# Graph network kernel: ScalarE scales the one-hot matrices ahead of the gathered rows

## The chip, the cores and the metric

The kernel runs on one core of a Trainium2 chip. A time is the device time of one execution in microseconds (us). The engines are TensorE (PE; its weight loads are listed as PEld), VectorE (DVE), ScalarE (ACT), GpSimd (POOL) and SyncE (SP), which here only starts DMAs. They run side by side, each its own list of instructions in order, and meet through semaphores: an instruction waits until a counter has reached a value, and what stands behind it on its engine waits with it.

## The reference

Two graph layers run over 12,500 nodes and 212,500 edges, the edges sorted by destination. The first is an equivariant attention layer, the second a convolution over the edges. The change lies in the second:

```python
hid = jax.nn.silu(edge_scalars @ fc_w1 * _inv(R))
w = hid @ fc_w2 * _inv(FC_HID)
w1, w2, w3, w4, w5 = jnp.split(w, [64, 128, 160, 192], axis=-1)
es, ev = h_s[edge_src], h_v[edge_src]
e0, e1 = edge_attr[:, :1], edge_attr[:, 1:4]
m_s1 = w1 * es * e0
m_s2 = w4 * jnp.einsum('eci,ei->ec', ev, e1) * _inv(3)
m_v1 = (w2 * es)[:, :, None] * e1[:, None, :]
m_v2 = w3[:, :, None] * ev * e0[:, :, None]
m_v3 = w5[:, :, None] * jnp.cross(ev, e1[:, None, :]) * _inv(2)
...
agg_s = jax.ops.segment_sum(mid_s, edge_dst, num_segments=n) * inv_nn
agg_v = jax.ops.segment_sum(mid_v, edge_dst, num_segments=n) * inv_nn
```

For each edge, 160 values of its source node are fetched (64 scalars and 32 vectors of 3), multiplied by 224 learned weights of that edge and by its four edge numbers (e0 and the direction e1), and summed into its destination node.

## The kernel before

The program is a row of phases. The convolution is the function `phase_conv`. Edges come in tiles of 128; a step treats `T` = 8 tiles as `PAIR_ITER` = 4 pairs, and there are 232 steps (`PAIR_ITERS`). The loop body is written out for `BODY` = 8 steps, so that the loop makes 29 turns. In each step:

- SP loads the records of four pairs four steps ahead: the edge scalars, the two end nodes and the four edge numbers (`conv_pair`).
- POOL gathers the source rows by indirect DMA two steps ahead (`conv_src`, plane 0 of the buffer).
- PE multiplies the edge scalars by the first weight (`net_map`, L1486); ACT applies silu to the result (`hidden`, L1542); PE makes the 224 edge weights of a pair (`edge_weights`, L1493 and L1494).
- DVE builds for each tile a 128 x 128 matrix of zeros and ones that says which edge goes to which node of the block (`one_hots`, L1583 to L1589, tile `conv_onehot`).
- ACT makes three scaled copies of each one-hot matrix, one for each component of the direction (`scale_onehots`, L1551, 24 instructions a step, tile `conv_scaled`), and one scaled copy of each source row (`scale_sources`, L1558, 8 instructions a step, plane 1 of `conv_src`).
- DVE forms the dot product of vector and direction once a step (`dots`, L1595 to L1602) and the products of weights and sources once a pair (`products`, L1613 to L1623).
- PE sums the products of a pair into the nodes with the one-hot and scaled matrices as the moving and the products as the other operand (`aggregate`, L1506 to L1515), and DVE adds the sums to what is carried from pair to pair (`accumulate`, L1633).

Nothing schedules at run time: each engine's order is the order in which its block is written, and the waits are written by hand. In step `it` (counted from 0; g is the pair, n its place in the step) the orders are:

- DVE: products(n=1), one_hots(it+1), accumulate(n=0), products(n=2), accumulate(n=1), products(n=3), accumulate(n=2), dots(it+1), products(n=0 of it+1), accumulate(n=3).
- PE: net_map(it+1), then for each n the edge weights of the next pair followed by the aggregate of this one.
- ACT: hidden(it+1), scale_sources(it+1), scale_onehots(it+1).

The waits that the argument below needs: products of a step wait for all 8 scaled sources of that step (`src0_done`), for its dots and for its edge weights (`w_done`); edge weights wait for the products of the pair before (`prod_done`); aggregate waits for the one-hots and for all 24 scaled ones of the step (`soh_done`); scale_onehots waits for one_hots (`oh_done`); scale_sources waits for the gathered rows (`src_landed`). Ahead of the loop, for step 0, ACT already runs hidden, scale_onehots, scale_sources in this order.

The later text calls the start of the first products of a step (n=0, the L1613 behind L1602) the step's mark.

Of the kernel before, what the change touches and what calls it, by code (L numbers as in the profile page):

```python
# [1357 lines left out]
def phase_conv(nc, x_table, record, step_tile, step_block, step_base, w1, agg):  # L1358
# [7 lines left out]
    with ExitStack() as ctx:  # L1366
# [31 lines left out]
        def turn_of(i, j):  # L1398

            return i * (BODY // SLOTS) + j // SLOTS  # L1400

        with nc.Block() as block:

            @block.sync
            def _(sp):
# [16 lines left out]
                def load(it, q):  # L1422
                    _, ts = nc.values_load_multi_w_load_instructions(
                        tiles_sb[0:1, bass.ds(PAIR_ITER * it, PAIR_ITER)], (mybir.EngineType.SP,), min_val=0, max_val=PAIRS - 1)
                    for n in range(PAIR_ITER):
                        sp.dma_start(pair[q][:, n, :], record[bass.ds(ts[n], 1), :, :].rearrange("a p c -> (a p) c"))\
                            .then_inc(rec_landed[q], 16)
# [3 lines left out]
                with sp.Fori(0, PAIR_ITERS // BODY) as i:  # L1431
                    for j in range(BODY):
                        it, q = BODY * i + j, j % SLOTS
                        hold(sp, sp_passed, (x_done, it + 1), (soh_done, it + 1), (src0_done, it + 1), (dot_done, it + 1),
                             (src_landed[q], 16 * T * (turn_of(i, j) + 1)))
                        load(it + SLOTS, q)
                        _, bs = nc.values_load_multi_w_load_instructions(
                            blocks_sb[0:1, bass.ds(PAIR_ITER * it, PAIR_ITER)], (mybir.EngineType.SP,), min_val=0, max_val=BLOCKS + RING - 1)
                        for n in range(PAIR_ITER):
                            g = PAIR_ITER * it + n  # L1440

                            hold(sp, sp_passed, (stored[n], 16 * (it + 1)))
                            hold(sp, sp_passed, (acc_done, 4 + 2 * (g + 1)))
                            sp.dma_start(rows[bass.ds(bs[n], 1), :, :].rearrange("a p f -> (a p) f"), acc[n][:, :])\
                                .then_inc(stored[n], 16)
# [89 lines left out]
            @block.scalar  # L1535
            def _(act):
                s = nc.scalar
                s.preload_act_table_set(SILU_TABLES)

                def hidden(it, h):  # L1540
                    act.wait_ge(x_done, it + 1)
                    s.activation(hid[h][:, :], banks[:, BX, :], ACT.Silu).then_inc(hid_done, 1)  # L1542

                def scale_onehots(it, q):
                    h = q % 2
                    act.wait_ge(oh_done, it + 1)
                    if not isinstance(it, int):
                        act.wait_ge(agg_done, 2 + 2 * PAIR_ITER * (it - 1))
                    for u in range(T):
                        for d in range(D):  # L1550
                            last = s.activation(scaled[h][:, u, d, :], onehot[h][:, u, :], ACT.Copy,  # L1551
                                                scale=geo[q][:, u // 2, u % 2, PLANE_AT[d]:PLANE_AT[d] + 1])
                    last.then_inc(soh_done, 1)

                def scale_sources(it, q, turn):
                    act.wait_ge(src_landed[q], 16 * T * (turn + 1))
                    for u in range(T):
                        last = s.activation(src[q][:, u, 1, 0:FEAT], src[q][:, u, 0, 0:FEAT], ACT.Copy,  # L1558
                                            scale=geo[q][:, u // 2, u % 2, 0:1])
                    last.then_inc(src0_done, 1)  # L1560

                hidden(0, 0)
                scale_onehots(0, 0)
                scale_sources(0, 0, 0)
                with act.Fori(0, PAIR_ITERS // BODY) as i:
                    for j in range(BODY):
                        it, h, coming = BODY * i + j, j % 2, (j + 1) % SLOTS
                        hidden(it + 1, 1 - h)
                        scale_sources(it + 1, coming, turn_of(i, j + 1))
                        scale_onehots(it + 1, coming)  # L1570

            @block.vector
            def _(dve):
# [383 lines left out]
```

## Time and profile before

| | us |
|---|---|
| median of 3 runs (11798.2 to 11808.1) | 11802.28 |
| the profiled execution | 11802.28 |
| its span, first to last instruction | 11800.4 |
| PE / DVE / ACT / POOL busy in the span | 8661.9 / 8296.5 / 5993.0 / 6408.1 |
| stretch of the convolution's steps | 8208 to 11340 |

The phases can be told apart in the 40 slices of the page: the attention layer's edges up to slice 19, its sums up to slice 24, the node phases up to slice 27, the convolution from slice 28 to 38, and a last node phase. In the rows, "busy" is time in which an engine ran an instruction; a bracket at a row's end gives the idle time of that engine just before it and what ended that. PEclk is TensorE's granted clock as a share of 2.4 GHz, so that 0.50 is 1.2 GHz. The chain that ended last is followed back by the page only through the last node phase, so that the convolution has to be read from its own stretch.

### The profile page before, as it was taken

What the parts mean: (1) busy time and instruction counts of PE and PEld (TensorE: products, weight loads), DVE (VectorE), ACT (ScalarE), POOL (GpSimd) and SP (SyncE); (2) the same over time, 40 slices, a digit from 0 to 9 for tenths busy, and PEclk for the clock granted to TensorE, in tenths of its full rate; (3) what the DMA queues carried; (4) which work ended last, traced back from release to release, by engine and by line L of the source; (5) the groups of instructions that cost most, each with busy time, mean ns of one, the idle gap of its engine ahead of it and who ended that gap; (6) DMA issues with size and microseconds to landing.
All of it is one profiled execution on the core that took longest, in us unless ns stands there. A gap on an engine that the chain in (4) does not pass through costs nothing. (4 is left out here: it accounts for less than half of the span.)

```text
span 11800.4 us, 201080 instructions
## 1 busy us (share of the span) xinstructions
PE 8661.9 (73%) x51550; PEld 6973.2 (59%) x51550; DVE 8296.5 (70%) x20853; ACT 5993.0 (51%) x14810; POOL 6408.1 (54%) x5659
## 2 busy tenths in 40 slices
PE   2368888888888888863777444444999999999976
PEld 1256666666666666642676333333777777777766
DVE  3268887777777777777878333334888888888854
ACT  0157777767777776750000000002777777777742
POOL 0067777777777777753888000001666666666620
PEclk7589999999999999986888555555999999999988
DMA  1133333333333333333555100001555555555553
GB/s 35 47 90 104 106 105 104 105 104 105 104 102 105 104 105 104 105 104 107 174 174 174 25 12 19 12 19 42 168 169 167 167 169 168 166 167 170 167 135 102
DMA packets 1025152, 1301.80 MB, mean 110 GB/s; under 512 B 356442, under 2 KB 662016, under 8 KB 1024516
## 3 DMA queue, kind: packets, MB, share of 16 engines
q1 hardware_dynamic: 773636, 838.93, 22.1%
q0 software_dynamic: 251136, 459.61, 15.9%
q14 instruction: 363, 2.97, 0.1%
q8 instruction: 17, 0.28, 0.0%
HBM read 830.83 MB, written 467.10 MB: 110 GB/s over the span
## 5 line engine op out<-in xcount | busy, mean ns | idle before, releaser
L1460 POOL DMA_INDIRECT conv_src<-conv_table,conv_pair x1872 | 1921.8, 1027 | 1236.0 <-DVE conv_prod L1623 620.2
L573 POOL DMA_INDIRECT att_dstg<-dst_table,att_rec x1680 | 1826.4, 1087 | 511.9 <-issue 509.2
L573 POOL DMA_INDIRECT att_srcg<-src_table,att_rec x1680 | 1750.2, 1042 | 530.0 <-issue 504.5
L1551 ACT ACTIVATE conv_scaled<-conv_onehot,conv_pair 128x128 f32<-128x128 f32 x5592 | 1659.3, 387 | 404.6 <-DVE conv_onehot L1589 404.6
L632 PE MATMUL att_banks<-att_ident,att_ch 128*128 128x128 f32 (+1 forms) x5004 | 717.4, 280 | 768.1 <-ACT att_chT L721 768.1
L632 PEld LDWEIGHTS att_banks<-att_ident,att_ch 128*128 128x128 f32 (+1 forms) x5004 | 555.7, 139 | 978.7 <-ACT att_chT L721 867.1
L1086 PE MATMUL attend_banks<-attend_wm,attend_onehot 128*128 128x168 f32 x4160 | 752.8, 350 | 391.7 <-POOL attend_wm L1067 213.0
L1506 PE MATMUL conv_banks<-conv_prod,conv_onehot 128*128 128x192 f32 x3712 | 1028.2, 359 | 0.6 <-ACT conv_scaled L1551 0.6
L645 PE MATMUL att_banks<-att_w_b,att_chT 128*128 128x224 f32 x3328 | 1022.1, 390 | 0.0
L1086 PEld LDWEIGHTS attend_banks<-attend_wm,attend_onehot 128*128 128x128 f32 x4160 | 726.6, 224 | 417.7 <-issue 226.1
L1633 DVE SCALAR_TENSOR_TENSOR conv_acc<-conv_acc,conv_keep,conv_banks 128x320 f32<-128x320 f32 x1856 | 887.2, 508 | 97.8 <-PE conv_banks L1515 94.7
L1454 POOL IOTA conv_number<- 128x128 f32 x1 | 0.2, 238 | 1672.1 <-POOLq L102 1672.1
L1064 POOL TENSOR_TENSOR attend_wm<-attend_msg,attend_kd 128x1024 f32<-128x1024 f32 (+1 forms) x260 | 773.4, 2994 | 151.3 <-DMA attend_kd<-keyed 110.5
L1493 PE MATMUL conv_banks<-conv_w_last,conv_hid 64*128 64x224 f32 x1858 | 615.1, 412 | 278.6 <-DVE conv_prod L1623 277.9
L642 PE MATMUL att_banks<-att_w_a,att_chT 128*128 128x160 f32 x3328 | 803.8, 324 | 0.6 <-DVE att_key L872 0.6
L721 ACT ACTIVATE att_chT<-att_banks 128x512 f32<-128x512 f32 (+1 forms) x1251 | 705.4, 609 | 119.3 <-PE att_banks L632 110.2
L1506 PEld LDWEIGHTS conv_banks<-conv_prod,conv_onehot 128*128 128x128 f32 x3712 | 570.9, 194 | 268.9 <-issue 140.9
L1513 PE MATMUL conv_banks<-conv_prod,conv_scaled 128*128 128x128 f32 x3712 | 727.7, 278 | 0.0
L1515 PE MATMUL conv_banks<-conv_prod,conv_scaled 128*128 128x128 f32 x3712 | 727.1, 278 | 0.0
L1508 PE MATMUL conv_banks<-conv_prod,conv_scaled 128*128 128x128 f32 x3712 | 727.1, 278 | 0.0
L1508 PEld LDWEIGHTS conv_banks<-conv_prod,conv_scaled 128*128 128x128 f32 x3712 | 671.8, 195 | 0.0
L647 PEld LDWEIGHTS att_banks<-att_w_c,att_chT 96*128 96x128 f32 x3328 | 648.7, 195 | 4.2
(339 smaller groups left out, 22158.3 us busy)
## 6 DMA issues: line engine op xcount, KB each, us to landing
agg<-conv_acc SPq DMA_DIRECT2D x928, 288.0 KB, 3.0
attend_msg<-messages SPq DMA_DIRECT2D x520, 320.0 KB, 3.0
messages<-att_msg SPq DMA_DIRECT2D x416, 320.0 KB, 2.3
conv_pair<-in_conv_rec SPq DMA_DIRECT2D x944, 70.0 KB
att_es<-in_att_es SPq DMA_DIRECT2D x212, 256.0 KB
conv_src<-conv_table,conv_pair POOLq DMA_INDIRECT x1872
out_row<-agg SPq DMA_DIRECT2D x14, 2016.0 KB, 10.2
att_srcg<-src_table,att_rec POOLq DMA_INDIRECT x1680
```

What stands on the lines that cost most here:

```text
L573: g.indirect_dma_start(out=rows[slot][:, u, :], out_offset=None, in_=table[:, :], in_offset=bass.IndirectOffsetOnAxis(ap=rec[q][:, UNIT * ...
L632: last = t.transpose(banks[0:hi - lo, BT + c % 2, u * P:u * P + P], ch[h][:, u, lo:hi], ident[:, :])
L642: t.matmul(out[:, 0:OUT_V], chT[:, 0, cols], w_a[:, :], start=True, stop=False, skip_group_check=True)
L645: t.matmul(out[:, OUT_S:OUT_V + VD], chT[:, 1, cols], w_b[:, :], start=False, stop=False, skip_group_check=True)
L1064: g.tensor_tensor(wm[h][:, :, lo:hi].rearrange("p u (n c) -> p u n c", n=HEADS), msg[h][:, :, lo:hi].rearrange("p u (n c) -> p u n c", n=H ...
L1086: last = t.matmul(banks[:, G * h + n, 0:MSG], onehot[h][:, n * QUAD + u, :], wm[h][:, n * QUAD + u, :], start=u == 0, stop=u == QUAD - 1)
L1460: g.indirect_dma_start(out=src[q][:, u, 0, :], out_offset=None, in_=x_table[:, :], in_offset=bass.IndirectOffsetOnAxis(ap=ends[q][:, u // ...
L1506: t.matmul(banks[:, first, 0:AGG_A - P], onehot[h][:, 2 * n + u, :], p[:, O_P:O_S2 + V], start=u == 0, stop=False, skip_group_check=True)
L1508: last = t.matmul(banks[:, first, AGG_A - P:AGG_A], scaled[h][:, 2 * n + u, 0, :], p[:, 0:P], start=False, stop=u == 1, skip_group_check=True)
L1513: t.matmul(banks[:, second, 0:P], scaled[h][:, 2 * n + u, 1, :], p[:, V:V + P], start=u == 0, stop=False, skip_group_check=True)
L1551: last = s.activation(scaled[h][:, u, d, :], onehot[h][:, u, :], ACT.Copy, scale=geo[q][:, u // 2, u % 2, PLANE_AT[d]:PLANE_AT[d] + 1])
L1633: v.scalar_tensor_tensor(new[:, lo:hi], old[:, lo:hi], k, banks[:, BA + 2 * (n % 2) + part, 0:hi - lo], ALU.mult, ALU.add).then_inc(acc_do ...
```

## The change

In ACT's block of the convolution the two calls in the loop body change places: after hidden, ACT now scales the one-hot matrices of the coming step and then its source rows. No instruction is added or dropped, and the waits stay with the instructions that they belong to.

```diff
                     for j in range(BODY):
                         it, h, coming = BODY * i + j, j % 2, (j + 1) % SLOTS
                         hidden(it + 1, 1 - h)
+                        scale_onehots(it + 1, coming)
                         scale_sources(it + 1, coming, turn_of(i, j + 1))
-                        scale_onehots(it + 1, coming)
```

On ACT, at the head of the loop body, the list of instructions reads as follows; a row with + is only in the change, one with - only in the kernel before. `conv_hid` is hidden, `conv_scaled` the scaled one-hots, `conv_src` the scaled sources; ISA, REGISTER_ALU are waits and address arithmetic.

```order
 L1565 ISA
 L1542 ACTIVATE conv_hid<-conv_banks 128x512
+L1548 ISA
+L1551 ACTIVATE conv_scaled<-conv_onehot,conv_pair 128x128 x24
 L1556 ISA
 L1558 ACTIVATE conv_src<-conv_src,conv_pair 128x160 x8
-L1548 ISA
-L1551 ACTIVATE conv_scaled<-conv_onehot,conv_pair 128x128 x24
```

The 24 scaled one-hots with their wait now stand ahead of the 8 scaled sources; the same happens in each of the 8 steps of the body.

On DVE, whose list is the same in both kernels, this is the end of a step in the loop body: the second half of accumulate(n=2) is followed by the dots of the coming step and its first products.

```order
L1633 SCALAR_TENSOR_TENSOR conv_acc<-conv_acc,conv_keep,conv_banks 128x320
L1633 SCALAR_TENSOR_TENSOR conv_acc<-conv_acc,conv_keep,conv_banks 128x256
L1595 COPY conv_dirs<-conv_pair 128x24
L1597 TENSOR_TENSOR conv_p<-conv_src,conv_dirs 128x768
L1600 TENSOR_TENSOR conv_dot<-conv_p 128x256
L1602 TENSOR_TENSOR conv_dot<-conv_dot,conv_p 128x256
L1606 REGISTER_ALU
L1608 ISA
L1613 TENSOR_TENSOR conv_prod<-conv_banks,conv_src 128x2x2x64
```

Nothing moved here; the last row is the instruction that waits for ACT's scaled sources of the coming step.

## Rows read from the trace of the kernel before

**Rows 1.** Windows, convolution's steps: stretch, length; busy PE, PEld, DVE, ACT, POOL; PEclk, DMA, GB/s.
```profile
8208.00:11340.00 3132.00, 2854.81 (x18948) 2292.97 (x18948) 2730.92 (x8322) 2380.62 (x7656) 1914.23 (x1866) 0.97 0.55 168
```

**Rows 2.** Waits, 8300 to 10900 us (193 steps): total us, times, longest.
```profile
PEld conv_banks L1493 <- DVE conv_prod L1623: 419.4, 385, 4.1
ACT conv_scaled L1551 <- DVE conv_onehot L1589: 343.0, 193, 5.7
ACT conv_hid L1542 <- PE conv_banks L1486: 282.6, 193, 3.4
PE conv_banks L1493 <- DVE conv_prod L1623: 223.1, 385, 3.9
DVE conv_prod L1613 <- issue: 128.8, 72, 4.6
```

**Rows 3.** Timeline of ACT, one step: start, length, instruction, count, idle before.
```profile
9503.61 0.60 ACT L1542 ACTIVATE conv_hid<-conv_banks 128x512 f32<-128x512 f32 x1 [1.29 <-PE conv_banks L1486]
9504.11 2.65 ACT L1558 ACTIVATE conv_src<-conv_src,conv_pair 128x160 f32<-128x160 f32 x8
9507.93 7.12 ACT L1551 ACTIVATE conv_scaled<-conv_onehot,conv_pair 128x128 f32<-128x128 f32 x24 [1.17 <-DVE conv_onehot L1589]
```

**Rows 4.** Timeline of all engines, the same step and the next one's start.
```profile
9502.70 0.42 DVE L1613 TENSOR_TENSOR conv_prod<-conv_banks,conv_src 128x256 f32<-128x256 f32 x1
...
9503.97 0.45 PE L1493 MATMUL conv_banks<-conv_w_last,conv_hid 64*128 64x224 f32 x1 [0.40 <-DVE conv_prod L1623]
...
9504.86 0.42 DVE L1613 TENSOR_TENSOR conv_prod<-conv_banks,conv_src 128x256 f32<-128x256 f32 x1
...
9506.58 1.23 DVE L1589 TENSOR_TENSOR conv_onehot<-conv_number,conv_rel 128x1024 f32<-128x1024 f32 x1
...
9512.72 0.48 DVE L1633 SCALAR_TENSOR_TENSOR conv_acc<-conv_acc,conv_keep,conv_banks 128x256 f32<-128x256 f32 x1 [0.30 <-PE conv_banks L1515]
...
9515.28 1.02 PE L1486 MATMUL conv_banks<-conv_pair,conv_net 128*128 128x512 f32 x2
9515.37 0.42 DVE L1613 TENSOR_TENSOR conv_prod<-conv_banks,conv_src 128x256 f32<-128x256 f32 x1
...
9517.22 0.59 PE L1506 MATMUL conv_banks<-conv_prod,conv_onehot 128*128 128x192 f32 x2
```

**Rows 5.** Timeline of all engines at the phase's start.
```profile
8219.10 2.66 ACT L1558 ACTIVATE conv_src<-conv_src,conv_pair 128x160 f32<-128x160 f32 x8 [3.50 <-DMA conv_src<-conv_table,conv_pair]
8221.85 0.42 DVE L1613 TENSOR_TENSOR conv_prod<-conv_banks,conv_src 128x256 f32<-128x256 f32 x1 [0.66 <-ACT conv_src L1558]
8223.12 0.74 PE L1493 MATMUL conv_banks<-conv_w_last,conv_hid 64*128 64x224 f32 x1 [11.34 <-DVE conv_prod L1623]
8224.93 0.42 DVE L1613 TENSOR_TENSOR conv_prod<-conv_banks,conv_src 128x256 f32<-128x256 f32 x1 [1.86 <-PE conv_banks L1494]
```

**Rows 6.** Timeline of DVE: a turn's last mark, the next products; then two steps later.
```profile
9408.00 0.42 DVE L1613 TENSOR_TENSOR conv_prod<-conv_banks,conv_src 128x256 f32<-128x256 f32 x1
...
9414.55 0.42 DVE L1613 TENSOR_TENSOR conv_prod<-conv_banks,conv_src 128x256 f32<-128x256 f32 x1 [4.49 <-issue]
...
9438.42 0.42 DVE L1613 TENSOR_TENSOR conv_prod<-conv_banks,conv_src 128x256 f32<-128x256 f32 x1
...
9440.94 0.42 DVE L1613 TENSOR_TENSOR conv_prod<-conv_banks,conv_src 128x256 f32<-128x256 f32 x1 [0.46 <-issue]
```

**Rows 7.** Timeline of DVE at the phase's end: the last mark.
```profile
11339.11 0.42 DVE L1613 TENSOR_TENSOR conv_prod<-conv_banks,conv_src 128x256 f32<-128x256 f32 x1
```

**Rows 8.** Timeline of PE: in the attention layer, then around a turn's end.
```profile
2030.99 0.64 PE L632 MATMUL att_banks<-att_ident,att_ch 128*96 128x128 f32 x4 [2.00 <-ACT att_chT L721]
...
2052.64 0.64 PE L632 MATMUL att_banks<-att_ident,att_ch 128*96 128x128 f32 x4 [3.04 <-ACT att_chT L721]
...
9415.82 0.70 PE L1493 MATMUL conv_banks<-conv_w_last,conv_hid 64*128 64x224 f32 x1 [3.71 <-DVE conv_prod L1623]
...
9420.20 0.45 PE L1493 MATMUL conv_banks<-conv_w_last,conv_hid 64*128 64x224 f32 x1
...
9422.96 0.45 PE L1493 MATMUL conv_banks<-conv_w_last,conv_hid 64*128 64x224 f32 x1
```

**Rows 9.** Windows behind three of these idles; the number after POOL is PEclk.
```profile
2031.00:2034.40 3.40, 3.40 (x27) 2.75 (x27) 2.18 (x8) 1.99 (x4) 2.49 (x4) 1.00 0.41 123
2052.60:2056.00 3.40, 3.36 (x18) 2.48 (x19) 1.83 (x7) 1.55 (x4) 2.52 (x3) 0.61 0.41 117
9415.80:9419.20 3.40, 3.38 (x13) 2.84 (x14) 3.24 (x10) 1.62 (x6) 2.32 (x2) 0.51 0.41 98
```

## The prediction, made before the changed kernel was run

> **What bounds the kernel now.** I read the 40 slices first, since the change touches only the convolution. They put it in the last third of the span; the stretch of its steps has a row of its own [rows 1]: 3132 us, in which PE is busy 2854.81, DVE 2730.92 and ACT 2380.62 us. The reader is to see two things there: no engine is full, and ACT, the only engine whose list changes, has about a quarter of the stretch idle.
>
> The waits come next [rows 2]. ACT idles in two places of every step: 343.0 us over 193 steps (1.78 each) ahead of the scaled one-hots, for DVE's one-hots, and 282.6 us (1.46) ahead of hidden, for PE. Nobody is listed as waiting for ACT. PE waits 223.1 us, all for DVE's products. DVE waits 128.8 us for no other engine ("issue"), in 72 places, three a turn.
>
> Then one step in time [rows 3, 4]. The mark falls at 9502.70 and again at 9515.37, so a plain step takes 12.67 us (others 12.73). It is a ring of PE and DVE: PE's sums of n=2 end, DVE accumulates (9512.72), runs the dots and the first products (9515.37), and these release PE's edge weights, which started 1.27 us after the mark in the step shown (9503.97 less 9502.70). ACT stands outside this ring, with slack at both of its outputs. The sources are ready at 9504.11 + 2.65 = 9506.76 and first read at 9515.37: 8.6 us of slack. The scaled one-hots are ready at 9507.93 + 7.12 = 9515.05 and first read by PE at 9517.22: 2.2 us of slack. The change takes from the one slack and gives to the other.
>
> **The change part by part.** *What the one-hots gain.* The scaling of one-hots can't start before DVE has built them. The row shows ACT idle for 1.17 us until exactly then [rows 3], with the sources long done. So the earlier place in the list moves the scaling by nothing: it still runs from 0.12 us after the one-hots' end (9506.58 + 1.23 = 9507.81). And PE never waited for it in a step. Gain: 0.
>
> *What the sources lose.* They used to run in the time in which ACT waited for the one-hots. Now ACT waits with them queued behind that wait, and they start when the 24 scalings have ended. Successive ACT groups overlap by 0.10 us (hidden 9503.61 + 0.60 against sources 9504.11), so they start 7.12 - 0.10 = 7.02 us after the scaling's start and end 2.65 later: 9507.93 + 9.67 = 9517.60. The first products wait for them. How quickly they follow is shown once, at the phase's start, where ACT's sources end at 8221.76 and the products start at 8221.85 [rows 5]: 0.09 us. The mark thus moves from 9515.37 to 9517.69, 2.32 us late. The dots, ahead of it on DVE, end by 9515.37 and are no longer what ends the wait.
>
> *Does the delay come back in every step?* The new wait closes a ring through ACT: mark, products, accumulate(n=3), products(n=1), one-hots, 24 scalings, 8 sources, next mark. From rows: mark to products(n=1) 9504.86 - 9502.70 = 2.16; to the one-hots' start 1.72; one-hots 1.23; to ACT 0.12; scalings and sources 9.67; to the mark 0.09. Sum 14.99 us. Nothing in it can slip, because DVE builds the coming one-hots only after products(n=1) of the present step, and those come behind its mark. The old ring of PE and DVE needs 12.7 us and fits inside. So does hidden (0.60 us, which now runs while ACT would wait for the one-hots) and ACT's jump at the end of a turn. A plain step becomes 14.99 us.
>
> *What else is on the ring.* In two steps of a turn DVE idles 0.46 us by itself ahead of products(n=1): mark to products is 9440.94 - 9438.42 = 2.52 in place of 2.16, so 0.36 more. At the end of each turn it idles 4.49 us there: 9414.55 - 9408.00 = 6.55, so 4.39 more [rows 6]. Both lie between mark and one-hots, so they add in full to the new ring. Before, PE's slow restart came on top of the second; now PE has slack for it. I count 58 short idles and 28 long ones between the first mark and the last, 20.9 + 122.9 = 143.8 us. The first step adds 0.92, since its products(n=1) came 3.08 after the mark (8224.93 - 8221.85) in place of 2.16 [rows 5].
>
> *The sum.* 232 x 14.99 = 3477.7, and 143.8 and 0.9: 3622.4 us from first to last mark. The kernel before takes 11339.11 - 8221.85 = 3117.3 [rows 5, 7]. Difference +505.1 us. The first mark itself does not move, since step 0 already had the new order; nor do the phases before and after.
>
> *The clock.* PE's work from the edge weights to the end of net_map (9515.28 + 1.02 = 9516.30) is 9516.30 - 9503.97 = 12.33 us [rows 4]. In a step of 14.99 us it then idles 2.66 us in one piece, where before it was 0.40. What such an idle does to the granted clock the rows show on both sides: after 2.00 us the clock stayed 1.00; after 3.04 it was 0.61, after 3.71 it was 0.51 [rows 8, 9], that is 1.2 GHz for most of that stretch. 2.66 lies between. If the clock falls, two prices: PE's own work is longer, 9420.20 - 9415.82 = 4.38 for a pair that takes 2.76 at 2.4 GHz, 1.6 us, which still fits in the 2.66 idle; and if the edge weights themselves run slowly, products(n=1) follow them after 8224.93 - 8223.12 = 1.81 us in place of 9504.86 - 9503.97 = 0.89, which is 0.92 us on the ring. A slow stretch uses up the idle that would cause the next one (2.66 - 1.6 = 1.1 us), so it can come in every second step at most. Ends: 0, and 116 x 0.92 = 107 us. The 2.66 is nearer to the 3.04 that fell, so I expect falls, but most of them to begin behind the edge weights, which are the first 0.6 us of work. I take a tenth of the steps, 23 x 0.92 = 21 us.
>
> *Cost on other queues.* SP's record loads wait for the sources too, for those of the step at hand, done before its mark in both orders; POOL's gathers wait for products, which keep their distance to the mark. Both get 2.3 us more a step. Price 0. An end below nothing: with 2.3 us of standstill a step DVE's 58 short idles may vanish, -20.9 us.
>
> Together +505.1 + 21 = +526 us on the profiled execution: span 12,326.5, and with the 1.9 us around the span 12,328; the profiled execution is itself the median, so no further step. Forecast 12,325 us, 4.4% slower.
>
> **The rivals.** *The clock costs more.* If the clock falls in every second step and under the weights each time, the time is 12,328 - 21 + 107 = 12,414. If it stays low for two stretches each time, PE's part can grow past the ring and the time goes beyond that. For it: 3.04 us of idle was enough once. Against it: the slow stretch eats the next idle.
>
> *The wait is absorbed.* ACT idled 3.2 us a step; if that is room enough, nothing changes: 11,802. It would need the one-hots 2.3 us earlier against the mark, but the row shows them ending 5.11 us behind it, and DVE has nothing it waits for in between that the change moves. The Trainium skill (Perfetto Trace Analysis, Identifying the Most-Contended Engine) says to look to the engine with the highest occupancy as the one to improve first. By that page PE would stay the bound and a new order on ACT, busy 76% of the stretch, would be worth nothing, which is this rival's time; the ring worked out above says otherwise, and no row here shows it yet.
>
> *Faster.* The scaled one-hots come early and PE's aggregate no longer waits for them. This decides only where the scaling's end lies behind the end of the edge weights. In the step shown it lies 2.2 us ahead (9515.05 against 9517.22), and no wait of PE for ACT is in the list of the stretch. Were the slack 0.3 us negative in each step, hidden by a wait put down to DVE, it would give 232 x 0.3 = 70 us: 11,732. The sources would then have to be needed later than the row shows.
>
> **How the numbers follow.** Forecast, with its clock term anywhere between 0 and its middle: 0.80. Clock costs more: 0.13. Absorbed: 0.04. Faster: 0.03. A difference of 0.2% (24 us) is about what a measurement of this kernel can tell from none. The range leaves out the small cases: below, the forecast without clock term and short idles, 12,328 - 21 - 21 = 12,286, less some 25 us for ring terms that I read from one step (0.1 us on a term is 23 us); above, the forecast with most of the 107: 12,395. So 12,260 to 12,395. Slower 0.93, same 0.04, faster 0.03.
>
> **What would show it.** DVE's L1613 behind the dots idle about 2.2 us in each step with ACT's L1558 as releaser, a group that was absent; ACT's sources starting at once behind the scalings and no idle ahead of hidden; marks 15.0 us apart, with 19.4 at a turn's end; PE's idle ahead of L1493 at 2.6 us; PEclk below 0.97 in the stretch. I am wrong if the marks stay near 12.7 us apart, if L1613's wait is ended by PE (then the clock decides), or if ACT's scaling starts earlier against the mark than 5.23 us.

## The result and the profile after

| | before | changed |
|---|---|---|
| median, us | 11802.28 (5 runs, 11791.61 to 11808.1) | 12285.94 (5 runs, 12283.43 to 12288.8) |
| span of the profiled execution | 11800.4 | 12284.4 |
| ratio to before | | 1.0411, 95% interval 1.0397 to 1.0425 |

The changed kernel is slower by 4.1%, 484 us, inside the range of 12,260 to 12,395 and 39 us below the forecast of 12,325.

One plain step in the changed kernel, DVE's timeline first (start, length, instruction, idle before it and what ended that). It answers to [rows 4].

```profile
9500.06 0.42 DVE L1613 TENSOR_TENSOR conv_prod<-conv_banks,conv_src 128x256 f32<-128x256 f32 x1 [1.21 <-ACT conv_src L1558]
9502.58 0.42 DVE L1613 TENSOR_TENSOR conv_prod<-conv_banks,conv_src 128x256 f32<-128x256 f32 x1 [0.46 <-issue]
9504.27 1.23 DVE L1589 TENSOR_TENSOR conv_onehot<-conv_number,conv_rel 128x1024 f32<-128x1024 f32 x1
...
9515.37 0.42 DVE L1613 TENSOR_TENSOR conv_prod<-conv_banks,conv_src 128x256 f32<-128x256 f32 x1 [2.38 <-ACT conv_src L1558]
```

ACT's timeline of the same step and PE's restart behind it, which answer to [rows 3] and to the PE row of [rows 4].

```profile
9505.62 7.12 ACT L1551 ACTIVATE conv_scaled<-conv_onehot,conv_pair 128x128 f32<-128x128 f32 x24 [5.03 <-DVE conv_onehot L1589]
9512.64 2.64 ACT L1558 ACTIVATE conv_src<-conv_src,conv_pair 128x160 f32<-128x160 f32 x8
9515.19 0.57 ACT L1542 ACTIVATE conv_hid<-conv_banks 128x512 f32<-128x512 f32 x1
...
9516.64 0.45 PE L1493 MATMUL conv_banks<-conv_w_last,conv_hid 64*128 64x224 f32 x1 [2.66 <-DVE conv_prod L1623]
```

The whole ring can be walked here: the mark at 9500.06, products(n=1) at 9502.58, one-hots at 9504.27 to 9505.50, ACT from 9505.62 to 9515.28 without a gap, the next mark at 9515.37. That is 15.31 us, of which 0.36 is DVE's short idle; steps without it take 14.98 to 15.00. The products wait 2.38 us for ACT, and PE idles 2.66 us until they are done. ACT waits in one place of this step, 5.03 us for the one-hots; its wait ahead of hidden, 282.6 us in [rows 2], is 5.1 us in the same stretch of time now.

Waits of the changed kernel, 8300 to 10900 us, against [rows 2] (a share of the records of the waiting products is missing, so totals of groups are lower bounds):

```profile
ACT conv_scaled L1551 <- DVE conv_onehot L1589: 874.0, 161, 9.3
...
PE conv_banks L1493 <- DVE conv_prod L1623: 444.8, 274, 3.8
DVE conv_prod L1613 <- ACT conv_src L1558: 312.7, 166, 2.5
...
DVE conv_prod L1613 <- issue: 97.7, 82, 4.6
```

The third row is the new one: nobody waited for ACT before. PE's wait for products doubled, from 223.1 to 444.8 us, though the same stretch of time now holds 26 steps fewer.

### The profile page after: what moved, and what is told of

The parts are those of the page before. It is cut to its first block and busy times, and to the rows that moved or that the text cites. A ratio compares the mean times of both kernels' runs of the same rounds, so it can differ in the third digit from the quotient of the medians.

```text
span 12284.4 us, 201080 instructions
## 1 busy us (share of the span) xinstructions
PE 8811.9 (72%) x51550; PEld 7117.1 (58%) x51550; DVE 8307.3 (68%) x20853; ACT 5973.8 (49%) x14810; POOL 6391.2 (52%) x5659
## 5 line engine op out<-in xcount | busy, mean ns | idle before, releaser
L573 POOL DMA_INDIRECT att_srcg<-src_table,att_rec x1680 | 1780.8, 1060 | 528.5 <-issue 499.4
L1493 PE MATMUL conv_banks<-conv_w_last,conv_hid 64*128 64x224 f32 x1858 | 625.2, 418 | 627.2 <-DVE conv_prod L1623 626.5
L1506 PE MATMUL conv_banks<-conv_prod,conv_onehot 128*128 128x192 f32 x3712 | 1070.3, 372 | 0.0
L1613 DVE TENSOR_TENSOR conv_prod<-conv_banks,conv_src 128x256 f32<-128x256 f32 x929 | 393.7, 424 | 689.8 <-ACT conv_src L1558 437.8
L1493 PEld LDWEIGHTS conv_banks<-conv_w_last,conv_hid 64*128 64x128 f32 x1858 | 286.7, 193 | 923.0 <-DVE conv_prod L1623 848.3
L1513 PE MATMUL conv_banks<-conv_prod,conv_scaled 128*128 128x128 f32 x3712 | 769.7, 292 | 0.0
L1508 PE MATMUL conv_banks<-conv_prod,conv_scaled 128*128 128x128 f32 x3712 | 764.6, 290 | 0.0
L1515 PE MATMUL conv_banks<-conv_prod,conv_scaled 128*128 128x128 f32 x3712 | 764.0, 290 | 0.0
```

The source lines that it names most:

```text
L573: g.indirect_dma_start(out=rows[slot][:, u, :], out_offset=None, in_=table[:, :], in_offset=bass.IndirectOffsetOnAxis(ap=rec[q][:, UNIT * ...
L1493: t.matmul(banks[:, BW, 0:WN], hid[h][0:S, cols], w_last[0:S, :], start=True, stop=True)
L1506: t.matmul(banks[:, first, 0:AGG_A - P], onehot[h][:, 2 * n + u, :], p[:, O_P:O_S2 + V], start=u == 0, stop=False, skip_group_check=True)
L1508: last = t.matmul(banks[:, first, AGG_A - P:AGG_A], scaled[h][:, 2 * n + u, 0, :], p[:, 0:P], start=False, stop=u == 1, skip_group_check=True)
L1513: t.matmul(banks[:, second, 0:P], scaled[h][:, 2 * n + u, 1, :], p[:, V:V + P], start=u == 0, stop=False, skip_group_check=True)
```

## The experiments

Each is timed side by side with the kernel before. The latter's median was 11788.59 us in the first four and 11788.71 in the last four, 14 us less than above. The forecasts were added up from 11,802 or 12,286, so a gain or a loss is taken here against the kernel before that was timed with it, where the changed kernel has +484 us; where a forecast in absolute numbers is met to a few us, these 14 us have a part in it, by luck.

### Finer waits: the first products need two sources

```diff
                     for u in range(T):
                         last = s.activation(src[q][:, u, 1, 0:FEAT], ...)
+                        if u == 1:
+                            last.then_inc(src0_first, 1)
                     last.then_inc(src0_done, 1)
...
-                    dve.wait_ge(src0_done, it + 1)
+                    dve.wait_ge(src0_first if n == 0 else src0_done, it + 1)
```

> The changed kernel, with one wait made finer: the first products of a step wait for the first two of the eight scaled sources only (a semaphore of its own), the other products for all eight. Order of every engine as in the changed kernel. My theory (the mark, the start of a step's first products, closes a ring through ACT's 24 scalings and the sources): six sources of 0.32 us leave the ring, a step is 14.99 - 1.91 = 13.08 us and at a turn's end 4.4 us more, so 8 x 13.08 + 4.4 + 0.7 = 109.8 us a turn against 107.9 before: 11,802 + 29 x 1.9 = 11,857, between 11,845 and 11,875. Rival, the clock (the loss of the changed kernel is PE working at 1.2 GHz behind its longer idle): PE's idle in the step shrinks from 2.66 to about 0.8 us, so it forecasts a full return, 11,802 and no remainder of 50 us. Rival, it matters only that sources stand behind the one-hots, not how many the products wait for: 12,286.

Measured: 11852.37 us, ratio 1.0058 (1.0041 to 1.0074). DVE's timeline, two marks in a row:

```profile
8292.63 0.42 DVE L1615 TENSOR_TENSOR conv_prod<-conv_banks,conv_src 128x256 f32<-128x256 f32 x1 [0.47 <-ACT conv_src L1558]
8305.71 0.42 DVE L1615 TENSOR_TENSOR conv_prod<-conv_banks,conv_src 128x256 f32<-128x256 f32 x1 [0.47 <-ACT conv_src L1558]
```

The step is 13.08 us, as the ring's sum says. 64 us of loss are left against the kernel before, where 55 were forecast; 420 of the 484 us come back though ACT's order is still the changed one. The loss is the number of ACT instructions between the one-hots and the mark, not the order as such. Neither rival leaves a remainder of this size: the position rival wanted 12,286, the clock rival nothing. What is above the forecast lies in the steps at a turn's end, which take 17.7 us as a rule and up to 19.1, where 13.08 + 4.39 make 17.5.

### Four of the 24 scalings behind the sources

```diff
-                        scale_onehots(it + 1, coming)
+                        scale_onehots(it + 1, coming, 0, 20)
                         scale_sources(it + 1, coming, turn_of(i, j + 1))
+                        scale_onehots(it + 1, coming, 20)
```

> The changed kernel, with 20 of the 24 scaled one-hots ahead of the 8 sources and the last 4 behind them. Ring theory: 4 x 0.293 = 1.17 us leave the ring, a step is 13.82 us, 231 x 1.17 = 270 us less than the changed kernel: 12,016, between 12,000 and 12,030. Clock rival: PE's idle falls to 1.5 us, below the 2.00 us after which the clock stayed up in the attention layer, so full return to 11,802. Position rival: 12,286.

Measured: 12016.88 us, ratio 1.02 (1.0183 to 1.0218). Two marks of it:

```profile
8287.45 0.42 DVE L1616 TENSOR_TENSOR conv_prod<-conv_banks,conv_src 128x256 f32<-128x256 f32 x1 [1.22 <-ACT conv_src L1560]
8301.27 0.42 DVE L1616 TENSOR_TENSOR conv_prod<-conv_banks,conv_src 128x256 f32<-128x256 f32 x1 [1.23 <-ACT conv_src L1560]
```

13.82 us a step, 1.17 less than 14.99, for four scalings: 0.29 us each, the distance at which they follow one another. The time falls with what is taken off the ring: 228 us of loss are left against the kernel before, where the forecast left 214. The 14 us more are again the steps at a turn's end, 18.7 us in place of 13.82 + 4.39 = 18.2. PE's idle has shrunk to 1.5 us, and the mean granted clock from 8300 to 11000 us is 0.97, as it is in the kernel before, without a return to the time before. The clock rival is out.

### Twelve of the 24 behind the sources

The same edit with 12 in place of 20.

> The changed kernel, with 12 of the 24 scaled one-hots ahead of the sources and 12 behind. Ring theory: the sources end 5.23 + 3.51 + 2.65 = 11.4 us behind the mark, earlier than the old ring of PE and DVE (12.73) needs them: no wait of the products for ACT. But the last scaled one-hot now comes 14.9 us behind the mark, in place of 12.35, and PE's first aggregate needs it at 12.73 + 1.85 = 14.58: a second ring, through the one-hots and the aggregate, of which a step is 12.94 us, 0.21 more than 12.73. 11,802 + 231 x 0.21 = 11,850, between 11,825 and 11,870, with ACT as releaser of PE's L1506. Clock rival and a ring through the sources alone: 11,802.

Measured: 11796.0 us, ratio 1.0006 (0.9997 to 1.0016). That is 7 us above the kernel before and within the interval no difference, where I had put 48 us. Waits of its trace, 8300 to 10900 us:

```profile
PE conv_banks L1493 <- DVE conv_prod L1626: 148.9, 243, 3.4
...
PE conv_banks L1506 <- ACT conv_scaled L1552: 55.1, 115, 0.5
```

The wait that I expected is there: PE's aggregate waits for the late scaled one-hots, 55.1 us in all. But PE's wait for products is 148.9 in place of 223.1 [rows 2], 74 us less. In the kernel before PE waits for DVE once more behind the aggregates of n=0 and n=1: 0.27 us for products(n=2), 7.1 us behind the mark, and when these products come depends on the mark alone. In this kernel PE waits 0.37 to 0.50 us at the aggregate of n=0, 2.3 us behind the mark, and the 0.27 us are gone. The new wait moved ahead of the old one and took its place; only what it has more is paid. A step takes 12.72 us or 12.84, and from the first mark to that of step 231 this kernel needs 3125.0 us against 3117.3. My second ring was drawn as if everything behind that aggregate moved with it. That the sources no longer cost anything (no wait of the products for ACT in the list) is as forecast.

### PE's idle filled

```diff
                         net_map(it + 1, (j + 1) % SLOTS, turn_of(i, j + 1))
+                        for _ in range(2):
+                            t.matmul(banks[:, 7, :], net[:, :], es[(j + 1) % SLOTS], start=True, stop=True)
```

> The changed kernel, with two matmuls more behind net_map in each step of the loop, into a PSUM bank that nobody reads, so that about 2 of PE's 2.66 us of idle are filled. Ring theory: PE isn't on the ring, the time stays at 12,286, between 12,270 and 12,300, with the granted clock of the stretch back at 0.97 or above. Clock rival: whatever part of the 484 us is the clock's comes back; if it is all of it, 11,802.

Measured: 12280.79 us, ratio 1.0422 (1.0405 to 1.044). Windows from 8500 to 11800 us, columns as in [rows 1], first of the changed kernel:

```profile
8500.00:11800.00 3300.00, 2734.98 (x17318) 2219.55 (x17319) 2505.97 (x7612) 2148.77 (x6965) 1746.43 (x1691) 0.93 0.47 145
```

and with PE's idle filled:

```profile
8500.00:11800.00 3300.00, 2956.66 (x18140) 2245.90 (x18140) 2489.40 (x7594) 2141.41 (x6960) 1736.20 (x1688) 0.98 0.47 145
```

PE is 222 us busier and its mean granted clock back from 0.93 to 0.98, above the 0.97 of the kernel before [rows 1]. None of the loss comes back: 492 us against the kernel before, where the changed kernel has 484, with intervals that overlap. By the marks it is 3612.1 us from the first to that of step 231, against 3605.9. What is more in it comes from ten steps right behind a turn's end, about 1 us in each: there the clock was low for longer, PE had the two matmuls more to do, and its edge weights came late without an idle ahead of them, so that products(n=1) follow the mark by 3.0 to 3.2 us in place of 2.16. So by the times no part of the loss is seen to be the clock's, within some 20 us; the marks put it at about 3 us, as the part on the clock below works out.

### A loop body of four steps

```diff
-BODY = 2 * SLOTS
+BODY = SLOTS
```

On the kernel before:

> The kernel before, with the loop body of the convolution written out for 4 steps in place of 8 (58 turns in place of 29), all orders kept. It tells what DVE's idle of 4.4 us at a turn's end is. If it is the reading of code that is too long to be kept (DVE has some 54 instructions a step), the shorter body is kept, and the 4.4 us, PE's slow restart behind it (about 1 us) and the two short idles of 0.36 us go: 28 x 5.4 + 58 x 0.36 = 172 us less, 11,620. If it is a fixed price of each jump, it is paid 57 times: 29 x 5.4 = 157 us more, 11,950. Both ends open, the first a little likelier.

Measured: 11622.33 us, ratio 0.9856 (0.9839 to 0.9872). On the changed kernel:

> The changed kernel (scaled one-hots ahead of the sources) with the loop body of 4 steps. On ACT's ring the idle at a turn's end and the short idles count in full, PE's slow restart not at all. If the shorter body is kept: 28 x 4.4 + 58 x 0.36 = 144 us less than 12,286, 12,142; if each jump has a fixed price: 29 x 4.4 = 128 us more, less the short idles, 12,400. The difference of changed to before then grows from 484 to 510 us in the first case, since PE's restart isn't saved.

Measured: 12140.35 us, ratio 1.0299 (1.0282 to 1.0316). DVE's idle for no other engine, in the waits of the first of the two, 8300 to 10900 us:

```profile
DVE conv_prod L1613 <- issue: 23.4, 102, 0.2
```

[rows 2] has 128.8 us with a longest of 4.6 there; now 23.4, and none above 0.2. The idle at a turn's end goes away when the body is half as long, so it is no fixed price of a jump. What goes away with it stands on the pages, among the DMA queues, as a queue of the kind "instruction" (packets, MB, share). In the kernel before:

```profile
q14 instruction: 363, 2.97, 0.1%
```

With the body of 4 steps:

```profile
q14 instruction: 22, 0.18, 0.0%
```

The changed kernel has the first of these lines too. From 8300 to 10900 us this queue moves 289 packets of 8 KB with the long body and none with the short one. At each of the 28 turn's ends of the kernel before five packets start between 1 us ahead of DVE's idle and 1 us behind it, two to four of them within it; elsewhere one starts every 10 to 15 us. So the idle goes with a reading of instructions. Which packet DVE waits for, and whether for one of these at all, no row shows; that last step is argued.

On the kernel before the edit gives 166 us. On the changed kernel it takes the loss against the kernel before from 484 to 352 us, 132 us, and by the marks 3605.9 - 3475.2 = 130.7 us, where the ring's count was 144 (28 idles of 4.4 us and 58 short ones). The rest stays as smaller idles: in every second step products(n=1) follow the mark by 2.31 or 2.27 us in place of 2.16. The two kernels now lie 518 us apart, 34 us more than with the long body, where 26 were forecast. They are PE's slow restart, which ACT's ring hides: at a turn's end a step of the kernel before takes 18.3 us in the mean, 1.2 more than 12.72 + 4.39, and 28 x 1.2 = 34 us; one of the changed kernel takes 19.3, no more than 14.99 + 4.39.

### Dots ahead of accumulate(n=2)

```diff
+                            if n == 2:
+                                dots(it + 1, coming, turn)
                             accumulate(g, h, n, it)
-                            if n == 2:
-                                dots(it + 1, coming, turn)
```

On the kernel before:

> The kernel before, with DVE's dots ahead of accumulate(n=2) instead of behind it. If the old step of 12.73 us is a ring of PE and DVE, in which DVE's wait of 0.30 us for PE's sums (ahead of accumulate(n=2)) delays dots and mark, the dots now fill that wait: mark 0.27 us earlier, and PE's idle of 0.40 ahead of the edge weights goes down to 0.1: 231 x 0.27 = 62 us less, 11,735, between 11,715 and 11,760. Rival: accumulate(n=2) is late by 2.1 us and PE's aggregate two pairs later waits for its PSUM bank; the row shows 1.9 us of room, so this rival forecasts no gain or up to 50 us more.

Measured: 11697.2 us, ratio 0.9919 (0.9903 to 0.9936), 91 us less where 62 were forecast. Its timeline, two marks in a row and what follows the second:

```profile
8290.17 0.42 DVE L1613 TENSOR_TENSOR conv_prod<-conv_banks,conv_src 128x256 f32<-128x256 f32 x1
...
8302.39 0.41 DVE L1613 TENSOR_TENSOR conv_prod<-conv_banks,conv_src 128x256 f32<-128x256 f32 x1
8302.76 0.30 PEld L1486 LDWEIGHTS conv_banks<-conv_pair,conv_net 128*128 128x128 f32 x2
8302.87 1.02 PE L1486 MATMUL conv_banks<-conv_pair,conv_net 128*128 128x512 f32 x2
...
8303.82 0.45 PE L1493 MATMUL conv_banks<-conv_w_last,conv_hid 64*128 64x224 f32 x1
```

PE no longer idles ahead of the edge weights of n=1 (no bracket in the last row; 0.40 us before [rows 4]). A plain step is 12.22 us (8302.39 less 8290.17), 0.5 shorter, not 0.27: what was saved ahead of the accumulation is only a part, the mark moves until it no longer holds PE. DVE now waits 0.26 us for PE's edge weights ahead of products(n=1) in its place. The other steps gain less. Those with a short idle take 12.77 us in place of 13.06, and those at a turn's end 18.3 us in the mean in both kernels, their idle included. From the first mark to that of step 231 this makes 3117.3 - 3031.2 = 86 us.

> Both edits on the kernel before: loop body of 4 steps and dots ahead of accumulate(n=2). If each works by its own mechanism the gains add up: with the code kept 11,800 - 172 - 62 = 11,565; with a fixed price of jumps 11,885.

Measured: 11507.79 us, ratio 0.9762 (0.9746 to 0.9779), 281 us less than before and the fastest of all. That is more than the two gains together (166 + 91 = 257). With the short body the steps at a turn's end and those with a short idle gain their 0.5 us too, 28 x 0.5 + 58 x 0.2 = 26 us.

## Why the prediction was right, and where its terms were off

**The bound, and what the one-hots gain.** Held. The scaling starts 0.12 us behind the one-hots in the kernel before (9507.93 against 9507.81) and in the changed one (9505.62 against 9505.50), so the earlier place gave nothing.

**What the sources lose.** Held: 2.38 us of wait at the mark, ended by ACT's L1558, where the forecast was a delay of 2.32; a plain step is 2.27 longer (14.99 against 12.72).

**The ring.** Held: 14.99 us forecast, 14.98 to 15.00 in plain steps, and 15.31 with the short idle. The three doses say that it is a ring: with all 24 scalings and 8 sources on it 14.99, with 4 scalings fewer 13.82, with 6 sources fewer 13.08, each where the sum puts it, and with 12 scalings fewer the old step rules again, to within 0.12 us. A wait that costs once would not scale with 231 steps.

**Idles at the turn's end and short ones.** Held. They count in full on the ring; the longest step of a turn is 19.4 us, as forecast. That the short ones might vanish, the end below nothing, didn't happen: [0.46 <-issue] stands in the first timeline.

**The sum.** Here a term was miscounted. The steps are counted from 0, and the last mark that I took from [rows 7], 11339.11, is the one of step 231. The kernel before has one more, that of step 232:

```profile
11354.58 0.42 DVE L1613 TENSOR_TENSOR conv_prod<-conv_banks,conv_src 128x256 f32<-128x256 f32 x1
```

Between the two marks that I subtracted lie 231 steps, and I multiplied by 232: 15 us too much. With 231 steps the sum is 3607.4 us. The changed kernel's first mark and its last two, of steps 231 and 232, are:

```profile
8219.54 0.42 DVE L1613 TENSOR_TENSOR conv_prod<-conv_banks,conv_src 128x256 f32<-128x256 f32 x1 [0.66 <-ACT conv_src L1558]
...
11825.40 0.42 DVE L1613 TENSOR_TENSOR conv_prod<-conv_banks,conv_src 128x256 f32<-128x256 f32 x1 [2.39 <-ACT conv_src L1558]
...
11840.39 0.42 DVE L1613 TENSOR_TENSOR conv_prod<-conv_banks,conv_src 128x256 f32<-128x256 f32 x1 [2.49 <-ACT conv_src L1558]
```

From the first to that of step 231 it took 3605.9 us. The difference to before is then 490 us by the sum without any clock term, and 488.6 was measured. The span grew by 4.6 us less, at its two ends. The first mark came 2.3 us earlier. Behind the mark of step 231 the kernel before took 461.3 us (11800.4 - 11339.11) and the changed one 459.0; the kernel before waited twice for stores in its last step, 1.24 and 1.80 us, and the changed one did not.

The 42 us from 12,328 to the 12,286 measured are thus 15 of the miscount, 21 of the clock term, 4.6 at the ends and 1.5 of the ring's terms. That the prediction names 12,286 as its sum without clock term and short idles is chance: the short idles are there.

**The clock.** The mechanism was seen, its price was mis-sized. I took 23 steps with slow edge weights, 21 us. Measured are about 3: products(n=1) of the 231 steps are 147.3 us later in all than 2.16 each, of which the idles make 143.8 and the first step 0.9. The clock did fall, 118 times in the 231 steps, turn's ends included. Behind PE's idles of 2.2 to 2.8 us it fell in 88 of 125 cases, behind those of 1.2 to 1.85 us in none of 82. Windows of the changed kernel behind the two restarts of PE, 9501.33 after 1.37 us of idle and 9516.64 after 2.66:

```profile
9516.60:9520.00 3.40, 3.36 (x16) 3.08 (x17) 3.14 (x11) 0.00 (x0) 1.99 (x3) 0.65 0.35 111
9501.30:9504.70 3.40, 3.37 (x25) 2.70 (x25) 2.78 (x11) 0.00 (x0) 2.00 (x3) 1.00 0.33 111
```

Behind 2.66 us it is 0.65 of 2.4 GHz, so 1.2 GHz for 70% of that stretch; behind 1.37 it stays. That is the alternation of the prediction: the slow stretch uses up the next idle. But the fall came behind the edge weights almost everywhere. L1493 at 9516.64 takes 0.45 us, its length at 2.4 GHz, and products(n=1) follow the mark by 2.16 us. What the clock slowed lay in the room that the ring leaves PE. The filled idle agrees: with fewer falls no time came back, and where the matmuls put in had used up that room, behind a turn's end, a low clock did cost 1 us a step.

**The rivals.** Absorbed: no. ACT was busy 76% of the stretch before, less than PE and DVE, and a new order of its list cost 4.1%. The Trainium skill (Perfetto Trace Analysis, Identifying the Most-Contended Engine) says that the engine with the highest occupancy is the one to improve first. For TensorE that section goes not by the matmuls' busy share but by useful work and the weight loads' share, here 2292.97 of 3132 us, 73% [rows 1]; by busy shares VectorE, with 87%, then stands first, and not TensorE as the prediction has it. By either, ScalarE isn't the engine to look at, and a new order of its list would be worth nothing; for an engine on a ring through others the measurement decides against that. Faster: no, PE never waited for scaled one-hots in these steps. The clock costs more: no, 3 us.

**Other queues.** Held: in the list of the changed kernel's waits from 8300 to 10900 us no wait of PE, DVE or ACT is ended by a DMA, by POOL or by SP.

## What to carry to other kernels

When work is reordered on an engine with idle time, ask what it used to run beside. The sources were free because they filled ACT's wait for the one-hots; put behind a wait whose release depends on the previous round of the same work, they close a ring, and each instruction on it costs its full spacing in every step. Draw the ring from waits and orders on all engines, sum it from one step of the timeline, and compare it with the step; then a change is worth what it takes off the longest one, down to the next one. And where a wait is added just ahead of another on the same engine, it costs only what exceeds the other.

## What was not expected of the hardware

- DVE's idle of 4.4 us at the end of each turn, with PE's restart behind it, is worth 166 us here and depends on the length of the loop body: 8 steps 4.4 us, 4 steps no more than 0.2. With it go the packets of the instruction queue, 363 against 22. I had put it only a little likelier than a fixed price.
- The granted clock fell behind idles of some 2.7 us, about once in two steps, mean 0.93, and cost some 3 us of 12,286, since PE had slack: here a falling clock was a price only where PE was on the path that sets the end.
